# Causal-mask multiply merged per bank, the bf16 state copy moved from VectorE to ScalarE, and the last stage cut from four buffers to two

**Profiler page.** How to read it: one execution, slowest core, us unless ns; L and a number is a source line. 1 busy time by engine, 2 the same in 40 slices (tenths; PEclk the granted TensorE clock), 3 DMA queues, 4 the chain that set the end, 5 groups by cost and what they waited for, 6 DMA issues and landing times.

```text
span 4627.2 us, 42022 instructions; the slowest of 8 cores (4597.7 to 4627.2 us)
## 1 busy us (share of the span) xinstructions
PE 3129.2 (68%) x13297; PEld 1260.0 (27%) x13297; DVE 1013.1 (22%) x1762; ACT 1088.0 (24%) x1495; POOL 43.7 (1%) x65
## 2 busy tenths in 40 slices
PE   0273433437626666666654299999999999999960
PEld 0132222223201111111112144444444444444420
DVE  4200333310233333333322211111111111111112
ACT  3222111122224433434322111111111111111110
POOL 0000000000000000000000000000000000000000
PEclk9986666658755555555557599999999999999985
DMA  4312000021000000000011402121303040404014
GB/s 151 100 19 37 18 15 14 19 46 29 17 0 1 0 1 1 0 1 0 1 41 46 78 1 41 33 48 26 55 18 64 10 73 1 73 1 73 1 54 164
DMA packets 56023, 158.53 MB, mean 34 GB/s; under 512 B 4224, under 2 KB 5248, under 8 KB 55808
## 3 DMA queue, kind: packets, MB, share of 16 engines
q0 software_dynamic: 39248, 95.54, 11.7%
q1 hardware_dynamic: 16560, 60.30, 3.7%
HBM read 209.42 MB, written 33.55 MB: 53 GB/s over the span
## 4 chain that ended last, share of the span: by engine, by line
PE 64%; DVE 12%; DMA 7%; issue 7%; ACT 7%; DVEq 1%; ACTq 1%; SPq 0%; POOLq 0%; PEldq 0%
PE pA L157 32%; PE pB L157 24%; PE ps L157 5%; ACT p2pb L892 2%; PE pw L157 2%; DMA p4s<-s_sp 2%; PE pt L162 2%; DMA p0x<-x 1%; DVE p2lb L944 1%; DVE p2pb L904 1%; ACT p2sq L815 1%; DVE p1scm L495 1%; ACT p2rlb L935 1%; DVE p2pb L906 1%; DMA p2h1t<-h_sp 1%
## 5 line engine op out<-in xcount | busy, mean ns | idle before, releaser
L157 PE MATMUL pB<-p3w,p3hid 128*128 128x512 bf16 x4096 | 889.2, 379 | 37.3 <-ACTq L96 36.2
L157 PE MATMUL pA<-h3T,p3w 128*128 128x512 bf16 x4096 | 891.9, 380 | 0.0
L1123 ACT ACTIVATE p3hid<-pA 128x512 bf16<-128x512 f32 x512 | 305.7, 597 | 1474.5 <-PE pA L157 1474.5
L1145 DVE SCALAR_TENSOR_TENSOR acc<-pB,p3comb,acc 128x512 f32<-128x512 f32 x256 | 192.2, 751 | 1618.3 <-PE pB L157 1618.3
L157 PEld LDWEIGHTS pB<-p3w,p3hid 128*128 128x128 bf16 x4096 | 398.5, 98 | 528.0 <-issue 52.2
L157 PEld LDWEIGHTS pA<-h3T,p3w 128*128 128x128 bf16 x4096 | 401.4, 98 | 485.0 <-issue 3.6
L157 PE MATMUL ps<-p2pb,p2vaug 128*65 128x512 bf16 x384 | 201.1, 626 | 106.6 <-DVEq L96 80.7
L944 DVE RECIPROCAL p2lb<-ps 64x512 f32<-64x512 f32 x64 | 214.4, 3350 | 208.9 <-PE ps L157 208.9
L892 ACT ACTIVATE p2pb<-pA,p2nmub 128x1024 bf16<-128x1024 f32 x160 | 178.1, 1113 | 224.0 <-PE pA L157 224.0
L157 PE MATMUL pw<-p2pb,p2vaug 128*65 128x512 bf16 x256 | 133.7, 625 | 140.4 <-DVEq L96 126.7
L892 ACT ACTIVATE p2pb<-pB,p2nmub 128x1024 bf16<-128x1024 f32 x160 | 178.1, 1113 | 105.8 <-PE pB L157 80.5
(11 more groups left out here) (164 smaller groups left out, 1898.3 us busy)
## 6 DMA issues: line engine op xcount, KB each, us to landing
p3w<-w POOLq DMA_DIRECT2D x16, 4096.0 KB, 26.6
p0x<-x SPq DMA_DIRECT2D x16, 512.0 KB, 4.1
xn_sp<-p0xn SPq DMA_DIRECT2D x16, 512.0 KB, 2.9
h_sp<-p0h1b POOLq DMA_DIRECT2D x16, 512.0 KB, 2.9
s_sp<-p1sout SPq DMA_DIRECT2D x16, 512.0 KB, 2.6
p2xnr<-xn_sp SPq DMA_DIRECT2D x16, 512.0 KB, 3.2
p4x<-x SPq DMA_DIRECT2D x16, 512.0 KB, 4.7
p4s<-s_sp SPq DMA_DIRECT2D x16, 512.0 KB, 5.5
```

The source lines that it names most:

```text
L157: t.matmul(o, l, r, start=st, stop=sp), sig=sig)
L1123: e.activation(hv[:, m, :], pb[:, 0:512], AF.Silu), sig=True)
L1145: e.scalar_tensor_tensor(c.acc[:, i * DM + dsl * 512:i * DM + (dsl + 1) * 512], pb[:, 0:512], comb[:, i * NEXP + e_:i * NEXP + e_ + 1], c. ...
```

**Timings so far.**

- median of 3 executions: 4632.17 us (4625.68 to 4726.6)
- the profiled execution's own time: 4628.88 us
- its span on the slowest core: 4627.2 us
- spans of the 8 cores: 4597.7 to 4627.2 us
- busy on that core: PE 3129.2, ACT 1088.0, DVE 1013.1 us

**Computes.**

```python
xn = layernorm(x)
# linear attention: 8 heads of 128
q, k, v = xn @ Wq.T, xn @ Wk.T, xn @ Wv.T
o = causal_linear_attention(q, k, v)     # running state = sum of k^T v, masked scores inside a chunk
denom = maximum(abs(sum(q * cumsum(k))), 1)
s = rmsnorm(o / denom) @ Wo.T
# block with softmax attention (16 heads) and 8 experts, top 2
h = xn + mla(rmsnorm(xn)); h = h + moe(rmsnorm(h))
y = x + s * silu(h)
```

**Modification.** In p1 the eight mask multiplies of a chunk, one for each head, become two, one for each PSUM bank, with the mask repeated over four heads by a step of zero. The cast of the state to bf16 goes from VectorE to ScalarE; in its place VectorE has a `nop` that signals, and TensorE gets a wait for ScalarE's copy before the output matmuls of the next chunk. In p4 four buffers of each kind become two (the semaphores of the loads too), and ScalarE's Silu waits for VectorE's last result instead of the result of four tiles before.

```diff
+    m_stb = None
...
-        for h in range(AH):
-            pb = c.ps[2 + h // 4]
-            sch.emit("vector", lambda e, h=h, pb=pb, d=scm[par]:
-                     e.tensor_tensor(d[:, 128 * h:128 * (h + 1)],
-                                     pb[:, 128 * (h % 4):128 * (h % 4 + 1)],
-                                     c.triu[:, :], OP.mult), sig=(h == AH - 1))
+        tri_b = bass.AP(c.triu.handle if hasattr(c.triu, "handle") else c.triu, 0,
+                        [[128, 128], [0, 4], [1, 128]])
+        for half in range(2):
+            sch.emit("vector", lambda e, half=half, d=scm[par], tb=tri_b:
+                     e.tensor_tensor(
+                         d[:, half * 512:(half + 1) * 512].rearrange("p (h t) -> p h t", t=128),
+                         c.ps[2 + half][:, 0:512].rearrange("p (h t) -> p h t", t=128),
+                         tb, OP.mult), sig=(half == 1))
         sch.certify("vector")
...
+        if m_stb is not None:
+            sch.wait("tensor", m_stb)
         for h in range(AH):
...
-            sch.emit("vector", lambda e: e.tensor_copy(state_b[:, :], state_f[:, :]),
-                     sig=True)
+            sch.emit("vector", lambda e: e.nop(nofuse=True), sig=True)
             sch.wait("scalar", sch.mark("vector"))
+            sch.emit("scalar", lambda e: e.copy(state_b[:, :], state_f[:, :]), sig=True)
+            sch.certify("scalar")
+            m_stb = sch.mark("scalar")
...
-    sch.stream("x4", "sync", 4)
-    sch.stream("s4", "sync", 4)
+    sch.stream("x4", "sync", 2)
+    sch.stream("s4", "sync", 2)
...
-    gf = [sb(f"p4g{i}", [128, DM], F32, side="left") for i in range(NB4)]
+    gf = [sb(f"p4g{i}", [128, DM], F32, side="left") for i in range(2)]
...
-        par = i % NB4
+        par = i % 2
...
-        if prev[par] is not None:
-            sch.wait("scalar", prev[par])
+        sch.wait("scalar", sch.mark("vector"))
         sch.emit("scalar", lambda e, i=i, par=par:
                  e.activation(gf[par][:, :], c.acc[:, i * DM:(i + 1) * DM], AF.Silu),
                  sig=True)
```

More of the change, by code:

```diff
@@ L1165, in p4_final @@
     sb = lambda n, sh, dt, side="left": c.sb(n, sh, dt, side=side, stack=pes)
-    NB4 = 4
-    gf = [sb(f"p4g{i}", [128, DM], F32, side="left") for i in range(NB4)]
[L1168 to L1172, removed]
+    gf = [sb(f"p4g{i}", [128, DM], F32, side="left") for i in range(2)]
+    xr = [sb(f"p4x{i}", [128, DM], F32, side="left") for i in range(2)]
+    sr = [sb(f"p4s{i}", [128, DM], F32, side="left") for i in range(2)]
+    yt = [sb(f"p4y{i}", [128, DM], F32, side="left") for i in range(2)]
+    prev = [None, None]
+    prev_y = [None, None]
     for i in range(NTI):
-        par = i % NB4
+        par = i % 2
         if prev[par] is not None:
```

**Effect.** The edit saved 0.97% of the run time.

The kernel after the change takes 0.9903 of the time of the kernel before (95% interval 0.989 to 0.9916): 4629 us x 0.9903 = 4584 us, inside the range and 6 us below the forecast.

What follows compares the result with a forecast made beforehand. The prediction took no engine as full in p1's chunk loop, with TensorE and VectorE taking turns. Its terms, 28 + 8 + 3 = 39 us off 4629 us, gave 4590 us, range 4568 to 4608 us.

Steps and rivals of the forecast that it cites:

- Where it acts: Chunk loop of p1: no engine is full, TensorE and VectorE take turns; all summed gains, 39 us, lie there.
- The masks' own time: Chunk loop of p1: two masks of 512 columns take 0.692 us each, like another VectorE multiply of that shape from PSUM.
- The wait it leaves: p1, before the output matmuls: ScalarE's copy of k becomes last releaser; matmuls start 1.75 us earlier a chunk, 28 us over 16.
- The cast: p1, state cast moved off VectorE: saves 0.55 us a chunk after the nop's cost, 8 us over 15.
- The clock: p1 output matmuls: a shorter gap may hold TensorE's clock up longer, worth some 3 us in all.
- The last stage: p4 should not move: loads issue only behind the tile's store; the Silu's 1.06 us fits into VectorE's 7.05 us wait.
- The way to slower: Stretch from 2150 to 4450 us: granted clock 0.91 drops two hundredths, costing about 50 us, time 4643 us; 0.02 slower by over 2%.

**Why the prediction was right, and which terms were off.**

The main cause of the outcome: merging the eight mask multiplies of a chunk into two. With that part alone the kernel took 0.9919 of the time before, against 0.9903 for the whole change, and the chunk loop of the linear attention became 40.0 of 47.2 us shorter. It acts twice. With that part alone TensorE starts its output matmuls 1.62 us earlier in a chunk (2.27 instead of 3.89 us after the first mask); and, because it has idled less, its clock no longer falls to 1.2 GHz soon after their start (they have a mean of 216 instead of 246 ns), so the stretch from them to VectorE's add into the state takes 2.20 instead of 3.02 us.

- **Where it acts.** The prediction said that in the chunk loop TensorE and VectorE take turns, so that time taken from VectorE there shortens the kernel; its sum held terms of that loop alone. Right: the loop went from 539.6 to 492.4 us, the two stages behind it from 3488.4 to 3488.6 us, the last one from 155.5 to 156.3 us.
- **The masks' own time.** The prediction priced a mask over four heads by a neighbour of the same shape, 0.692 us. It measured 0.692 us, in bf16 output and with a mask read by a step of zero. One of 128 columns took 292 ns, so 384 more columns cost 400 ns, 1.04 ns each, and by a straight line through these two widths 292 - 128 x 1.04 = 159 ns do not depend on the width. Six such pieces and six gaps of 0.103 us (from 8 masks in 3.06 us) make 1.57 us, which is 3.06 - 1.49 us. No column became cheaper. The Trainium skill, "VectorE: DVE Perf Modes", section "The perf-mode tier table (the rule you actually need)", says that a two-tensor operation with an operand in PSUM stays in the lowest rate, for which it gives 2293 ns at 2048 elements (with operands in SBUF). The trace agrees: the straight line would give 2292 ns there, an estimate.
- **The wait it leaves, 28 us.** The prediction said that ScalarE's copy of k would now be the last to release the output matmuls, and that they would start 1.75 us earlier. The releaser is right. The size was 1.53 us as a mean, 24.2 us over the 16 chunks. What failed was the choice of one chunk as typical: its masks had a stall of 0.46 us where most other chunks have a gap of 0.1, so its wait was 4.17 us where the mean is 3.89.
- **The cast, 8 us.** It was put at 0.55 us a chunk, for a cast and a gap less a nop. The step went from 2.40 to 1.75 us, 0.65 us, 9.9 us in 15 chunks; with the cast moved alone the loop was 8.9 us shorter and the kernel took 0.9986 of the time (0.9975 to 0.9997). ScalarE needs 1044 ns for it where VectorE needed 694; that is off the path, because it runs beside VectorE's sum of k. One price was put at nothing: TensorE's added wait for the copy. The copy of the state ended long before, yet from the first mask to the first output matmul it took 0.10 us more with the cast moved alone (3.99 against 3.89) and 0.09 us more with both parts than with the masks alone (2.36 against 2.27), some 1.5 us in all. The added wait is the only edit on that path; how it costs this was not shown.
- **The clock, 3 us.** The prediction said that a shorter gap may keep TensorE's clock up longer in the output matmuls. The mechanism was right and the term mis-sized by a factor of four: 0.75 us a chunk, 11.6 us in all. The 3 us had been worked out from no row, and it counted the output matmuls alone, where the state's matmuls behind them gained too. The trace before already showed that there was more to gain. In the chunk that was read, the first output matmuls on the state started 0.16 us apart and nearly all later ones 0.27 us (granted clock 1.00, then 0.50), and the state's eight ran at 308 ns each, where the scores, of the same shape, took 219 ns. So nearly the whole block of 3.02 us was at the lower clock. That this is a matter of TensorE's idle time was shown with masks and cast left as they were and 14 extra matmuls a chunk run during the wait: output matmuls at 216 instead of 246 ns, the loop 13.0 us shorter, the kernel at 0.9969 (0.9956 to 0.9982).
- **The Wo block** (the multiply by Wo at the end of a chunk) was left out of the sum. It became 0.18 us a chunk shorter on the profiled core, 3.4 us in all (1.1 of them in the first chunk): its matmuls start 0.43 us apart and later 0.22, and the step from one to the other came earlier in nine of thirteen chunks, later in three. Summed over all chunks, the terms are 24.2 + 11.6 + 9.9 + 3.4 = 49.1 us; the other steps became 0.9 us longer and the end of the last chunk 1.0, which leaves the 47.2 us of the loop.
- **The last stage.** It was said not to move, since its loads are issued only behind the store of the tile before, whatever the number of buffers, and the Silu's 1.06 us fits into the wait for a load. Right: changed alone, in one execution, that stage took 156.1 us against 155.5. The profile after still shows VectorE waiting some 7 us a tile for the load.
- **The way to slower,** a lower clock in the long stages behind, did not come: the stretch of 3488 us has a granted clock of 0.80 before and 0.79 after, and the same length to 0.2 us. (The price was put at 50 us and the time at 4643 us; 4590 + 50 is 4640.)

The forecast of 4590 us, 39 us off 4629, was 6 us above the measured 4584. Against the sums measured in the loop the wait was taken 3.8 us too large, cast, clock and Wo block together 13.9 us too small; with the 1.9 us that became longer elsewhere in the loop this gives its 47.2 us, and the stages before and behind it were 1.9, 0.2 and 0.8 us longer in these two traces. That the forecast came so close is in part luck: errors of 13.9 us on one side and 3.8 + 1.9 + 2.9 = 8.6 us on the other left some 6 us.

**What to carry to other kernels.**

Where two engines take turns, price a change by the wait that ends last, with means over all repeats rather than one of them, and look at what ends next: here it was ScalarE's copy, 0.18 us behind the shortened masks. Then ask what a shorter wait does to the engine that waited: compare the mean duration of its matmuls behind the wait with the same shape elsewhere; if they are longer and the granted clock is lower, the wait may cost twice, and extra matmuls that fill it show whether it does. By the same comparison something is left here: the 16 matmuls of the Wo block, behind a wait of some 14 us for the output, have a mean of 531 ns after the change, those of the same shape that make v 379 ns. The v block takes 3.62 us and the Wo block 5.45, so 1.8 us a chunk, some 29 us in all by this estimate, still go to the lower clock; no run tried to win them. An instruction that fits beside another engine's work may move to a slower engine at little cost (here 0.1 us a chunk for the added wait), but buffers brought nothing in a stage where one queue issues load, wait and store in that order.

**What the runs showed of the hardware that was not expected.**

In the chunk that was read after the change, TensorE's clock did not fall in a wait of 2.55 us or in the matmuls behind it (granted 1.00); in the chunk read before the change, with a wait of 4.34 us, it did not fall in the wait either (1.00), but 0.33 us into the output matmuls (0.50 from there, and in the state's). Matmuls that compute nothing of use, run during that wait, kept it up: 1.00 in the same place, and the kernel as a whole became faster by 0.3% with 224 matmuls more. The Trainium skill, "TensorE: Matmul & The Clock Gate", section "What's actually happening", puts it so: "the default state is throttled, and activity releases the throttle". The trace agrees: in the chunk read after the change, behind a wait of 14 us and eight transposes, the granted clock was 0.50 in the first 3.3 us of the Wo block and 0.98 in its last 1.8 us.

The shorter wait did not keep the clock in every chunk: the state's matmuls had a mean of 251 ns over the loop after the change, 238 ns with the masks merged alone and 218 ns with the extra matmuls, so in some chunks the clock still fell towards the end of the block. And single instructions sometimes start some 0.35 us late (a gap of 0.46 instead of 0.1 us between two masks before, 0.52 instead of 0.17 us ahead of a reciprocal after), at different places in different chunks; what holds them stays open.
